# The depthwise sums of a convolution stage divided anew among VectorE, GpSimd, ScalarE and the DMA engines

### What is the reference?

```python
# x is (2, 384, 128, 128), float32; layer 0:
qkv = jnp.einsum('bchw,oc->bohw', _gn(x), w_qkv)    # 1x1 convolution, 384 -> 1152 channels
qkv = _dwconv3x3(qkv, w_dw)                         # 3x3 depthwise, padding SAME: nine products and eight sums
q, k, v = jnp.split(qkv, 3, axis=1)                 # then eight heads of 48 channels
q, k = _l2norm(q), _l2norm(k)
attn = jnp.einsum('bhcn,bhdn->bhcd', q, k) * temperature
for kk, a in zip([24, 32, 36, 38], [a1, a2, a3, a4]):
    out = out + a * jnp.einsum('bhcd,bhdn->bhcn', _topk_softmax(attn, kk), v)
x = x + jnp.einsum('bchw,oc->bohw', out, w_proj)
# layer 1 (not touched here): group norm, 1x1 convolution, a filter of 8x8 blocks in the
# frequency domain, 3x3 depthwise convolution, gelu gate, 1x1 convolution, added to x
```

### What was edited?

The work of stage a's depthwise convolution is divided anew. VectorE leaves the last tap of four of its six tiles (2 to 5) to GpSimd, not of three (0 to 2). Of the sixteen sums of GpSimd's two tiles in a block, twelve are made by DMA: a product lies in one of four `sent` buffers, and a DMA that GpSimd issues adds it to `pool_y` (`accum_op`); each such link of a tile waits for the one before it, and the last two sums of a tile are GpSimd's own. GpSimd makes the two centres and six of the twelve products itself; ScalarE makes the other six, and the products of the sums that stay with GpSimd. The orders of GpSimd, ScalarE and the issues of the sync engine are rewritten for this; `lead` has one buffer for two, `product` three for four, and the scratch memory for software-made DMAs is set to 8192 bytes.

```diff
@@ -310,13 +310,17 @@
             CHAIN = len(DVE_TAPS)
             EARLY = 3
             LATE = CHAIN - EARLY - 1
-            POOL_TAPS = len(DVE_TAPS)
-            PRODUCTS = 4
-            SHARED, WITH_VECTOR = [0, 1, 2], 2
-
-            ADDED = [(2, 0), (0, 0), (0, 1), (2, 1), (0, 2), (0, 3), (2, 2), (0, 4), (0, 5), (0, 6), (0, 7)
-                     ] + [(1, i) for i in range(POOL_TAPS)]
-            THIS_CHUNK = len(ADDED) - POOL_TAPS
+            POOL_TAPS = CHAIN
+            SHARED, WITH_VECTOR = [2, 3, 4, 5], 2
+
+            SENT = [(1, 4), (0, 0), (1, 5), (0, 1), (0, 2), (0, 3), (1, 0), (0, 4), (1, 1), (1, 2), (0, 5), (1, 3)]
+            SENT_BACK = [(1, 4), (1, 5)]
+            SENT_BY_POOL = [(1, 4), (0, 0), (0, 1), (1, 0), (1, 2), (0, 5)]
+            LINKS = 6
+            SENT_BUFFERS = 4
+            ADDED = [(0, 6), (0, 7), (2, 5), (1, 6), (1, 7), (2, 2), (2, 3), (2, 4)]
+            ADDED_BACK = [(0, 6), (0, 7), (2, 5), (1, 6), (1, 7)]
+            PRODUCTS = 3
             PIECES = [(0, R // 2), (R // 2, R)]
...
-            POOL_CENTRE_AT = {6: 0, 16: 1}
-            PRODUCT_AT = {6: [(2, 0, 0)], 7: [(0, 0, 0)], 8: [(0, 1, 0)], 9: [(2, 1, 0)], 10: [(0, 2, 0)], 11: [(0, 3, 0)],
-                          12: [(2, 2, 0)], 13: [(0, 4, 0)], 14: [(0, 5, 0), (0, 6, 0)], 15: [(0, 7, 0)],
-                          16: [(1, 0, 0)], 17: [(1, 1, 0)], 0: [(1, 2, 1)], 1: [(1, 3, 1), (1, 4, 1)],
-                          2: [(1, 5, 1)], 3: [(1, 6, 1)], 4: [(1, 7, 1)]}
+            PRODUCT_AT = {0: [(0, 7, 1)], 2: [(2, 5, 1)], 5: [(1, 6, 1)], 6: [(1, 7, 1)], 9: [(2, 2, 0)], 11: [(2, 3, 0)], 15: [(2, 4, 0)], 16: [(0, 6, 0)]}
+            SENT_AT = {2: [(1, 3, 1)], 4: [(1, 5, 1)], 10: [(0, 2, 0), (0, 3, 0)], 11: [(0, 4, 0)], 15: [(1, 1, 0)]}
...
-            lead = sb("lead", [P, 2, CW])
+            lead = sb("lead", [P, CW])
             pool_y = sb("pool_y", [P, 2, CW])
             product = sb("product", [P, PRODUCTS, CW])
+            sent = sb("sent", [P, SENT_BUFFERS, CW])
...
+            added, sends, made = {}, [], {}
+            for it in range(C + 1):
+                for e, i in ADDED:
+                    c = it - ((e, i) in ADDED_BACK)
+                    if 0 <= c < C:
+                        added[c, e, i] = len(added)
+                for e, i in SENT:
+                    c = it - ((e, i) in SENT_BACK)
+                    if 0 <= c < C:
+                        who = (e, i) in SENT_BY_POOL
+                        made[c, e, i] = sum((e_, i_) in SENT_BY_POOL for _, e_, i_ in sends) if who else sum(
+                            (e_, i_) not in SENT_BY_POOL for _, e_, i_ in sends)
+                        sends.append((c, e, i))
+
+            def wait_free(engine, n):
+
+                if n >= SENT_BUFFERS:
+                    c, e, i = sends[n - SENT_BUFFERS]
+                    engine.wait_ge(sent_added[e], (c * LINKS + i + 1) * 16)
...
                 def carry_turned(c, d):
-                    sp.wait_ge(y_ready, c * KT + d + 1)
+                    if d in SHARED:
+                        sp.wait_ge(products, added[c, WITH_VECTOR, d] + 1)
+                        sp.wait_ge(late_taps, (c * KT + d + 1) * LATE)
+                    else:
+                        sp.wait_ge(y_ready, c * KT + d + 1)
                     carry(c, TURNED[d])
...
+                def carry_pooled(c, e):
+
+                    sp.wait_ge(products, added[c, e, POOL_TAPS - 1] + 1)
+                    by_pool = [made[c, e, i] for i in range(LINKS) if (e, i) in SENT_BY_POOL]
+                    if by_pool:
+                        sp.wait_ge(sent_by_pool, max(by_pool) + 1)
+                    by_scalar = [made[c, e, i] for i in range(LINKS) if (e, i) not in SENT_BY_POOL]
+                    if by_scalar:
+                        sp.wait_ge(sent_by_scalar, max(by_scalar) + 1)
+                    sp.wait_ge(pool_centred[e], c + 1)
                     carry(c, POOLED[e])
+
+                def store_pooled(c, e):
+                    sp.wait_ge(pooled, added[c, e, POOL_TAPS - 1] + 1)
                     store(c, e, pool_y[:, e])
...
+                sp.wait_ge(row_kept, QT)
+                sp.dma_start(lead_d[:, 0:2 * W], lead[:, 0:2 * W]).then_inc(lead_stored, 16)
+                for c in range(C + 1):
+                    if 0 < c and c + 1 < C:
+                        load(c + 1)
                     if c > 0:
+                        store_lead(c - 1)
                         carry_turned(c - 1, 3)
-                        store_lead(c - 1)
+                        carry_pooled(c - 1, 0)
                         carry_turned(c - 1, 4)
+                        carry_turned(c - 1, 2)
+                        store_pooled(c - 1, 0)
+                        carry_pooled(c - 1, 1)
+                    if c < C:
+                        carry_turned(c, 1)
+                    if c > 0:
+                        store_pooled(c - 1, 1)
+                    if c < C:
+                        carry_turned(c, 0)
+                    if c > 0:
                         carry_turned(c - 1, 5)
-                        finish_pooled(c - 1, 1)
-                    if c + 2 < C:
-                        load(c + 2)
...
-                    carry_turned(c, 0)
-                    carry_turned(c, 1)
-                    carry_turned(c, 2)
-                    finish_pooled(c, 0)
...
-                    if d - 2 in SHARED:
-                        act.wait_ge(late_taps, (c * KT + d - 1) * LATE)
+                    if (d - 2) % KT in SHARED:
+                        after(act, late_taps, (c * KT + d - 1) * LATE)
                     else:
                         after(act, y_ready, c * KT + d - 1)
                     tap_product(acc[d % 2], TURNED[d], FIRST_TAP).then_inc(centred, 1)
 
-                def pool_centre(c, e):
-                    wait_window(c, POOLED[e])
-                    after(act, v_stored[e], c * 16)
-                    tap_product(pool_y[:, e], POOLED[e], FIRST_TAP).then_inc(pool_centred, 1)
+                def sent_product(c, e, i):
+                    n = sends.index((c, e, i))
+                    wait_free(act, n)
+                    tap_product(sent[:, n % SENT_BUFFERS], POOLED[e], DVE_TAPS[i]).then_inc(sent_by_scalar, 1)
 
                 def pool_product(c, e, i):
-                    n = nth_added(c, e, i)
+                    n = added[c, e, i]
                     t, tap = (TURNED[i], DVE_TAPS[-1]) if e == WITH_VECTOR else (POOLED[e], DVE_TAPS[i])
                     if e == WITH_VECTOR:
...
-                        if j in POOL_CENTRE_AT:
-                            pool_centre(c, POOL_CENTRE_AT[j])
...
+                        for e, n, chunks in SENT_AT.get(j, []):
+                            if c >= chunks:
+                                sent_product(c - chunks, e, n)
...
-                def split_low(c):
+                def split_low(c, k):
+                    if not 0 < c < C:
+                        return
                     pool.wait_ge(x_loaded, (c + 1) * 16)
                     pool.wait_ge(high_loaded, c * 16)
-                    for k in range(T):
-                        nc.gpsimd.tensor_tensor(x_low[:, c % 2, k], chunk_x[:, k], x_high[:, c % 2, k].bitcast(F32),
-                                                ALU.subtract).then_inc(xn_ready, 1)
-
-                def convolve(c, some):
-                    for e, i in some:
-                        n = nth_added(c, e, i)
-                        to = pool_y[:, e] if e < WITH_VECTOR else y[:, i % 2]
-                        if e == WITH_VECTOR:
-                            pool.wait_ge(late_taps, (c * KT + i + 1) * LATE)
-                        elif i == 0:
-                            pool.wait_ge(pool_centred, c * 2 + e + 1)
-                        else:
-                            pool.wait_ge(pooled, nth_added(c, e, i - 1) + 1)
-                        pool.wait_ge(products, n + 1)
-                        nc.gpsimd.tensor_tensor(to, to, product[:, n % PRODUCTS], ALU.add).then_inc(pooled, 1)
-                        if e == WITH_VECTOR:
-                            pool.wait_ge(pooled, n + 1)
-                            pool.sem_inc(y_ready, 1)
-
-                for c in range(C):
-                    if c > 0:
-                        convolve(c - 1, ADDED[THIS_CHUNK:THIS_CHUNK + 2])
-                        if c + 1 < C:
-                            load_high(c + 1)
-                        convolve(c - 1, ADDED[THIS_CHUNK + 2:])
-
-                    early_ones = 3 if c == 0 else 0
-                    convolve(c, ADDED[:early_ones])
-                    if c == 0:
-                        load_high(1)
+                    nc.gpsimd.tensor_tensor(x_low[:, c % 2, k], chunk_x[:, k], x_high[:, c % 2, k].bitcast(F32),
+                                            ALU.subtract).then_inc(xn_ready, 1)
+
+                def pool_centre(c, e):
+
+                    if not 0 <= c < C:
```

(154 more changed lines are left out.)

### Where does the old version spend its time?

The page is one execution under the profiler, slowest core; times in us unless marked ns, Lnnn a source line. Parts: engine busy times, 40 slices in busy tenths (PEclk is TensorE's granted clock), DMA queues, the critical chain, the costliest instruction groups (busy, mean ns, idle before and its releaser), DMA issues. The chain is left out here.

```text
span 1559.2 us, 20526 instructions; the slowest of 8 cores (1546.9 to 1559.2 us)
## 1 busy us (share of the span) xinstructions
PE 1260.5 (81%) x7389; PEld 996.2 (64%) x7389; DVE 1356.9 (87%) x1389; ACT 1117.3 (72%) x1635; POOL 1193.8 (77%) x547
## 2 busy tenths in 40 slices
PE   0029689999898898898889898861789999798997
PEld 0018577777676676677667676741578877697773
DVE  3774799999999999999999999988998998516998
ACT  1014689999999999899999899983243544248874
POOL 2001789999999999999999999796488889327774
PEclk9999777889999999999999999975777889799998
DMA  7960342243233324224323330109657662000012
GB/s 203 327 217 1 100 137 88 77 137 102 87 111 105 124 72 142 85 87 131 102 89 112 103 124 31 58 28 259 215 173 248 220 209 85 0 1 0 37 41 87
DMA packets 97177, 177.57 MB, mean 114 GB/s; under 512 B 7908, under 2 KB 61236, under 8 KB 96948
## 3 DMA queue, kind: packets, MB, share of 16 engines
q1 hardware_dynamic: 88980, 152.13, 30.0%
q0 software_dynamic: 6000, 23.59, 5.1%
q10 hardware_dynamic: 2096, 0.54, 0.2%
HBM read 128.93 MB, written 31.59 MB: 103 GB/s over the span
## 5 line engine op out<-in xcount | busy, mean ns | idle before, releaser
L727 DVE SCALAR_TENSOR_TENSOR banks<-u,taps,banks 128x1024 f32<-128x1024 f32 x624 | 768.3, 1285 | 40.9 <-ACT banks L577 32.5
L681 POOL TENSOR_TENSOR pool_y<-pool_y,product 128x1024 f32<-128x1024 f32 x256 | 612.5, 2395 | 38.4 <-ACT product L577 13.9
L473 PE MATMUL banks<-x_high,wq_high 128*128 128x512 f32 x864 | 371.4, 430 | 0.0
L577 ACT ACTIVATE product<-u,taps 128x1024 f32<-128x1024 f32 x304 | 354.2, 1181 | 0.7 <-POOL pool_y L681 0.7
L473 PE MATMUL banks<-x_low,wq_high 128*128 128x512 f32 x864 | 353.3, 409 | 0.0
L473 PE MATMUL banks<-x_high,wq_low 128*128 128x512 f32 x864 | 352.7, 408 | 0.0
L484 PE MATMUL banks<-identity,y 128*128 128x128 f32 x768 | 129.0, 294 | 95.5 <-ACT qkT L617 80.2
L559 ACT ACTIVATE u<-banks,bias 128x512 f32<-128x512 f32 (+1 forms) x256 | 180.4, 705 | 28.8 <-PE banks L473 28.4
L473 PEld LDWEIGHTS banks<-x_low,wq_high 128*128 128x128 f32 x864 | 170.4, 197 | 39.9
L473 PEld LDWEIGHTS banks<-x_high,wq_high 128*128 128x128 f32 x864 | 171.7, 199 | 37.2 <-ACT lead L552 3.4
L473 PEld LDWEIGHTS banks<-x_high,wq_low 128*128 128x128 f32 x864 | 171.6, 199 | 31.1
(11 more groups left out here) (163 smaller groups left out, 2003.7 us busy)
## 6 DMA issues: line engine op xcount, KB each, us to landing
a_x<-in_x SPq DMA_DIRECT2D x16, 1536.0 KB, 8.4
x<-in_x SPq DMA_DIRECT2D x16, 1536.0 KB, 11.3
st_x<-in_x SPq DMA_DIRECT2D x15, 1536.0 KB, 26.7
x_high<-in_x POOLq DMA_DIRECT2D x15, 1536.0 KB, 8.3
v_scratch<-pool_y SPq DMA_DIRECT2D x32, 512.0 KB, 2.9
p_loaded<-v_scratch SPq DMA_DIRECT2D x16, 1024.0 KB, 6.7
u<-u SPq DMA_DIRECT2D x88, 128.0 KB, 2.2
p_window<-lead_scratch SPq DMA_DIRECT2D x16, 640.0 KB, 7.3
```

What stands on the lines that cost most here:

```text
L473: last = nc.tensor.matmul(up[h], w[:, k, columns(t)], xp[:, c % 2, k, h * HALF:(h + 1) * HALF], start=(k == 0 and i == 0), stop=(k == T - ...
L577: return nc.scalar.activation(image(to), shifted(t, tap), ACT.Copy, scale=taps[:, t, tap:tap + 1])
L681: nc.gpsimd.tensor_tensor(to, to, product[:, n % PRODUCTS], ALU.add).then_inc(pooled, 1)
L727: nc.vector.scalar_tensor_tensor(image(to), shifted(t, tap), taps[:, t, tap:tap + 1], image(acc[d % 2]), ALU.mult, ALU.add).then_inc(done, 1)
```

### What were the times without the change?

| | before |
|---|---|
| time, median of three runs (lowest to highest) | 1559.15 us (1558.46 to 1565.54) |
| the profiled execution: its time, and the span of its slowest core | 1560.94 us, 1559.2 us |
| busy share of the span: VectorE, TensorE, GpSimd, ScalarE | 87%, 81%, 77%, 72% |
| spans of the eight cores | 1546.9 to 1559.2 us |

### Faster or slower?

Slower: a run takes 3.0% more time than it did.

The changed kernel takes 1608.99 us (1603.89 to 1610.39), against 1560.02 us for the kernel before (medians of four executions of each): 3.0% slower, ratio 1.0302 with a 95% interval of 1.028 to 1.0324. The span of the slowest core in the profiled execution is 1608.6 us, against 1559.2.

What follows compares the result with a forecast made beforehand. VectorE was taken to set the pace (busy 57.4 of 58 us), GpSimd almost as full. 1559 less 20.6 for VectorE's sums plus 2 for waits gave about 1541 us, range 1532 to 1588, with chance 0.58 of faster.

Steps and rivals of the forecast that it cites:

- One sum less on VectorE is worth 20.6 us: First stage: one VectorE sum of 1.285 us fewer in each of 16 blocks, 20.6 us, all on the path if others keep up.
- A block is 58.2 us: Middle of the first stage: a row block holds VectorE for 45 sums of 1.285 us and one small sum, about 58.2 us.
- A link lands in 4 to 5 us: Chain of six accumulating transfers: each estimated at 4 to 5 us, with issue 5 to 6; whole chain about 42 us, under 57.
- Waits cost 2 us in all: GpSimd works in order and loses some slack waiting in the chain; 2 us in all allowed for that.
- GpSimd's load: Per block GpSimd loses 11 sums (26.4 us), gains eight copies (8.8) and 12 issues (9.4): 8 us under to 2 over.
- The named way to a slower time: Accumulating transfers take 8.3 us, so a chain makes a block 63 us, not 58.2; about 1640 us; chance of slower overall 0.28.

### Why was the prediction wrong?

The forecast was 18 us faster; the kernel became 49 us slower. The main cause is the transfers ("links") that replace twelve of GpSimd's sums in a block: they accumulate, an accumulating transfer of 512 KB takes 2.74 us of all sixteen DMA engines where a plain one takes 1.28 (the share of the queue that carries them, less its loads, over 192 transfers), and twelve of them a block raise the engines' busy share from 0.32 to 0.87, so that they land 6.0 us after their issue and GpSimd, which issues them in a fixed order between its other work, waits 137.5 us for them. With the same transfers as plain copies, the same in number, size and place, they land in 3.2 us and the kernel takes 1532.24 us for 1608.99. Accumulating half the columns, so that a transfer lands in 3.9 us, it takes 1537.86 us. The new orders, the buffers and the scratch memory are the same in these kernels, so by themselves they do not make it slow.

- **"One sum less on VectorE is worth 20.6 us": right.** With links cut to an eighth of their columns, a block of eight image rows takes 54.2 us instead of 55.5, and VectorE is full (573.6 of 580 us); 1.3 us in 16 blocks is 21 us. That kernel took 1528.64 us, faster than the one before by more than this term: its first blocks were shorter by more, so that the fourth of the loads that GpSimd issues goes out 17 us earlier (298.1 us for 315.4).
- **"A block is 58.2 us": wrong.** It was VectorE's count of sums in a block times the mean duration in the profile, 1285 ns. The durations overlap: a sum of 1.28 us that starts at 651.20 is followed by one that starts at 652.40, and in the kernel before 49 of VectorE's instructions fit into 58 us. The block was 55.5 us, so the chain of six transfers, each waiting for the one before, had to fit into 54, not 57.
- **"A link lands in 4 to 5 us": the failed step.** The shortest in the changed kernel is 4.5 us, the median 6.0, the longest in 260 to 890 us 9.8. The estimate took each link by itself, from the landing of a plain transfer and of a load in the kernel before, and the sum has no term for the DMA engines: twelve times 2.74 is 33 us of all sixteen in a block of 59.4. Everything else on them slows too: in the middle of the stage the carries of border rows from 2.2 to 4.0 us, the load of 1536 KB from 8.4 to 10.1. By the Trainium skill, in "DMA: Bandwidth & Descriptors", section "Rules for kernel authors", an accumulating DMA reads its destination and writes it later, so that the next one has to wait for the semaphore of the one before; the chain's waits in this trace are of that kind (137.5 us), and what the engines read inside a transfer no run here shows.
- **"Waits cost 2 us in all": wrong.** GpSimd, which works in order, waits 137.5 us for links. The last sum of a tile of VectorE's, which it makes behind such a wait, comes late; ScalarE's next product waits for it (97.2 us), TensorE's transposes too (65.5 us), and VectorE waits for centres, the first taps of its tiles, that ScalarE makes after that product (66.5 us, before the change 22.4). ScalarE's product waits there for the buffer that the sum frees; the change left three such buffers of four, and no run here shows what a fourth would give back. Putting those sums ahead of the sends did not help: 1629.84 us, with ScalarE waiting 105.6 us for buffers whose links had not landed. So the late landing costs in either order.
- **GpSimd's load: it ended under its earlier one, as forecast.** It is busy 453.5 us of 580, before 553.8. Its copies took 1.39 us, not 1.10, and its issues 0.94, not 0.79, but these are not the cause: with links of an eighth the issues are slower still (1.04) and the kernel takes 1528.64 us.
- **The end of the stage was left out.** The last tile is now one of those that GpSimd finishes, so the attention matrix's last products wait for it: 23.0 us instead of 8.5 from VectorE's last tile to the next stage. GpSimd has two sums, a product and a send of its own ahead of that sum, and begins it 4.8 us after VectorE is done; with links of an eighth it is 4.5 us, and the whole still 18.9. So 10.4 of the 14.5 us more come from the division of work and its order, and not from the links' size.
- **The named way to a slower time was right that links land too late, but not in how that costs.** It put them at 8.3 us, so that a chain of six no longer fits into a block, and the time at 1640. At the measured 6.0 us, six links with their issue of 0.94 and the 8.8 us that the forecast put beside them make about 50 us (an estimate), which still fits, and only 57 of the 192 sends stand idle for the link before. The loss came by waits in GpSimd's order, and 6.0 us were enough for 1609.

What stays open is how the loss divides between the links and the other transfers on the same busy engines. In the changed kernel's waits, links stand for 137.5 us in front of GpSimd's sends, and the carries, stores and loads of the stage for 33.7 us on all engines, which speaks for the links. But three runs that were to part them, with other traffic beside plain or small links and with the chain taken away, all made links and carries late together (links 4.9 to 8.9 us, carries 4.8 to 5.9) and took 1619 to 1655 us. The one without the chain, at a share of 0.95, was slow (1628.65 us) by waits for buffers, stores and carries, so a chain is not needed for such a loss.

### What carries over to other kernels?

Moving sums to accumulating DMAs is paid in DMA-engine time: count it for a whole block as for any engine (number of transfers times the time for which one holds the engines, with what is there already), before asking whether one transfer's latency fits. A chain of transfers costs little while each lands within the work beside it (here at 3.9 us: 1537.86 us, against 1528.64 with the smallest transfers); beyond that every engine that works in order passes the wait on (at 6.0 us: 1608.99). The length of a block is read from an instruction that comes once in it, not from a count times a mean.

### What did the runs show of the hardware?

- Accumulation in SBUF doubles a transfer's time on the engines: 2.74 us of all sixteen for 512 KB against 1.28 (worked out from the software queue's share of the span), and its shortest landing was 4.5 us against 2.9.
- The issue of an accumulating DMA keeps GpSimd longer than that of a plain one of the same shape (0.94 to 1.05 us against 0.57), and the rows around it last longer: sums 2.6 to 2.8 us beside accumulating links, 2.40 beside plain ones, copies 1.39 against 1.12.
- On engines that are 0.81 busy, a transfer of 64 KB lands in 4.9 us, where it takes 2.5 at a share of 0.46: there a plain one of 512 KB landed in 5.3 us, at a share of 0.82, so that eight times the size made little difference.
